# A third pair's score rows placed by TensorE instead of through DRAM, with new engine orders

## The diff under test

Pair 2 joins the pairs that TensorE places; pair 3 alone still goes through DRAM. Besides, all five engines get new orders. The code of the steps is the same.

```diff
-PLACED = (0, 1,)
+PLACED = (0, 1, 2,)
...
     "SP": """
         load_x.0 load_consts.0 load_decay.0 load_lin_qk.0 load_x.1 load_lin.0 load_wlin.0 load_x.2
-        load_cross.0 load_band.0 load_mix.0 load_pick.0 load_had.0 load_x.3 load_ffn.0 load_ones.0 store1.2
-        store2.2 store3.2 store1.3 store2.3 load_rows.2 store3.3 rows_m.0 load_rows.3 rows_m.1 rows_m.2
-        load_gate.0 rows_m.3 load_gate.1 load_gate.2 load_gate.3 store_y.0 store_y.1 store_y.2 store_y.3""",
+        load_cross.0 load_band.0 load_mix.0 load_had.0 load_x.3 load_ffn.0 load_ones.0 load_pick.0 store1.3
+        store2.3 rows_m.0 store3.3 load_rows.3 rows_m.1 rows_m.2 load_gate.0 load_gate.1 load_gate.2
+        load_gate.3 rows_m.3 store_y.0 store_y.1 store_y.2 store_y.3""",
     "PE": """
...
-        place.0.0@0 den_t.3@7 v.1@4 qk.1@6 place.0.1@0 lin_out.3@5 qk.2@4 max.0.0@0 less1.1 max.0.1@2 less1.2
-        less2.1 max.0.2@0 less2.2 qk.3@7 max.0.3@2 max.0.4@4 less1.3 up_w.0@6 place.1.0@0 less2.3 warm.2@6
-        place.1.1@0 max.1.0@4 m_t.0@6 max.1.1@0 max.1.2@2 max.1.3@4 max.1.4@0 max.2.0@2 max.2.1@4 v.2@7
-        prob.0.0@0 v.3@6 prob.0.1@2 max.2.2@0 m_t.1@7 pv.0.0 prob.0.2@4 max.2.3@2 pv.0.1 prob.0.3@0 pv.0.2
...
+        qk.0@2 den_t.2@3 lin_out.1@0 less1.0 v.0@1 lin_out.2@5 less2.0 den.3@7 mix_bias.0@4 v.1@6 place.0.0@0
+        den_t.3@5 qk.1@7 place.0.1@0 lin_out.3@4 v.2@6 max.0.0@0 qk.2@5 max.0.1@2 less1.1 max.0.2@0 less1.2
+        less2.1 max.0.3@2 qk.3@4 max.0.4@0 less2.2 warm.2@7 less1.3 place.1.0@0 v.3@7 less2.3 m_t.0@6
+        max.1.0@2 max.1.1@0 place.1.1@4 place.2.0@0 max.1.2@4 prob.0.0@0 max.1.3@2 prob.0.1@4 max.1.4@0 pv.0.0
+        prob.0.2@2 pv.0.1 prob.0.3@4 max.2.0@0 pv.0.2 m_t.1@7 prob.0.4@2 pv.0.3 max.2.1@4 w_mean.0@7
+        place.2.1@0 pv.0.4 max.2.2@4 max.2.3@0 prob.1.0@2 att2.0@7 max.2.4@4 prob.1.1@2 pv.1.0 prob.1.2@0
+        pv.1.1 prob.1.3@2 max.3.0@4 prob.1.4@0 m_t.2@7 max.3.1@2 pv.1.2 max.3.2@4 pv.1.3 max.3.3@2 pv.1.4
...
     "ACT": """
...
-        sum_weights.0 sum_weights.1 exp_lin.3 part1.0 spread_v.0 part2.0 raise_weights.0 part3.0
-        round_weights.0 keep_lo.0.0 spread_v.1 part1.1 keep_lo.0.1 part1.2 part2.1 part2.2 part3.1 part3.2
-        part1.3 part2.3 keep_up.0 keep_lo.1.0 part3.3 keep_lo.1.1 keep_m.0 spread_v.2 exp.0.0 spread_v.3
...
+        copy_xn1_t.3 sum_weights.1 exp_lin.3 part1.0 part2.0 spread_v.0 part3.0 spread_v.1 keep_lo.0.0 part1.1
+        keep_lo.0.1 part1.2 part2.1 part2.2 part3.1 part1.3 part2.3 spread_v.2 keep_lo.1.0 keep_m.0 spread_v.3
+        part3.2 part3.3 keep_lo.1.1 keep_lo.2.0 exp.0.0 exp.0.1 exp.0.2 exp.0.3 keep_m.1 exp.0.4 keep_lo.2.1
+        copy_att2.0 raise_weights.0 exp.1.0 round_weights.0 exp.1.1 exp.1.2 exp.1.3 keep_m.2 exp.1.4
+        raise_weights.1 copy_att2.1 copy_att2_t.0 exp.2.0 relu_mix.0 exp.2.1 exp.2.2 keep_m.3 exp.2.3
+        copy_att2_t.1 exp.2.4 copy_x2_t.0 relu_mix.1 copy_att2.2 keep_up.0 exp.3.0 exp.3.1 copy_x2_t.1
+        exp.3.2 exp.3.3 copy_att2_t.2 exp.3.4 relu_mix.2 round1.0 copy_att2.3 lower_q1.0 round_weights.1
+        round1.1 copy_x2_t.2 relu_up.0 copy_att2_t.3 square.0 lower_q1.1 relu_mix.3 keep_down.0 relu_up.1
...
     "DVE": """
...
-        max.0.2 clip_weights.0 max.0.3 max.0.4 keep_hi.1.0 combine_max.0 parts_m.0 keep_hi.1.1 max.1.0 max.1.1
-        max.1.2 max.1.3 max.1.4 combine_max.1 max.2.0 parts_m.1 max.2.1 max.2.2 max.2.3 max.2.4 combine_max.2
...
+        combine_max.0 parts_m.0 keep_hi.1.0 max.1.0 max.1.1 keep_hi.1.1 keep_hi.2.0 max.1.2 max.1.3 max.1.4
+        combine_max.1 parts_m.1 max.2.0 max.2.1 keep_hi.2.1 scale_weights.0 max.2.2 max.2.3 divide2.0 max.2.4
...
```

More of the change, by code:

```diff
@@ L60 @@
+        store2.3 rows_m.0 store3.3 load_rows.3 rows_m.1 rows_m.2 load_gate.0 load_gate.1 load_gate.2
+        load_gate.3 rows_m.3 store_y.0 store_y.1 store_y.2 store_y.3""",
     "PE": """
-        warm.0@7 xn1_t.0@6 warm.1@5 lin_qk.0@4 lin_v.0@3 xn1_t.1@2 lin_qk.1@1 xn1_t.2@0 lin_v.1@7 den.0@6
-        lin_qk.2@5 den_t.0@2 lin_v.2@4 lin_out.0@3 xn1_t.3@0 den.1@1 mix_bias.0@7 lin_qk.3@6 den.2@2 lin_v.3@5
-        qk.0@4 v.0@3 den_t.1@0 less1.0 w_mean.0@7 den_t.2@1 lin_out.1@2 less2.0 den.3@6 lin_out.2@5
@@ L64 @@
-        place.0.0@0 den_t.3@7 v.1@4 qk.1@6 place.0.1@0 lin_out.3@5 qk.2@4 max.0.0@0 less1.1 max.0.1@2 less1.2
-        less2.1 max.0.2@0 less2.2 qk.3@7 max.0.3@2 max.0.4@4 less1.3 up_w.0@6 place.1.0@0 less2.3 warm.2@6
-        place.1.1@0 max.1.0@4 m_t.0@6 max.1.1@0 max.1.2@2 max.1.3@4 max.1.4@0 max.2.0@2 max.2.1@4 v.2@7
-        prob.0.0@0 v.3@6 prob.0.1@2 max.2.2@0 m_t.1@7 pv.0.0 prob.0.2@4 max.2.3@2 pv.0.1 prob.0.3@0 pv.0.2
-        max.2.4@4 prob.0.4@2 pv.0.3 max.3.0@0 prob.1.0@4 pv.0.4 prob.1.1@2 max.3.1@0 prob.1.2@4 pv.1.0 m_t.2@7
@@ L69 @@
[L69 to L73, removed]
@@ L74 @@
-        q1_t.1@3 up.1@4 ct.3@5 q1_t.2@2 had2.0@6 x2_t.3@7 up.2@0 had1.3@3 had2.1@1 q2_t.0@4 q1_t.3@5 down.0@2
-        up.3@7 had2.2@0 q2_t.1@6 down.1@3 q2_t.2@4 had2.3@5 down.2@1 q2_t.3@2 down.3@7""",
-    "ACT": """
-        exp_decay.0 copy_xn1_t.0 exp_lin.0 copy_xn1_t.1 exp_lin.1 copy_xn1_t.2 exp_lin.2 copy_xn1_t.3
-        sum_weights.0 sum_weights.1 exp_lin.3 part1.0 spread_v.0 part2.0 raise_weights.0 part3.0
-        round_weights.0 keep_lo.0.0 spread_v.1 part1.1 keep_lo.0.1 part1.2 part2.1 part2.2 part3.1 part3.2
-        part1.3 part2.3 keep_up.0 keep_lo.1.0 part3.3 keep_lo.1.1 keep_m.0 spread_v.2 exp.0.0 spread_v.3
[L81 to L87, removed]
@@ new lines @@
+        warm.0@7 xn1_t.0@6 warm.1@5 lin_qk.0@4 lin_v.0@3 xn1_t.1@2 lin_qk.1@1 xn1_t.2@0 lin_v.1@7 lin_qk.2@6
+        den.0@5 lin_v.2@2 den_t.0@4 xn1_t.3@3 den.1@0 lin_out.0@1 lin_qk.3@7 den.2@5 lin_v.3@6 den_t.1@4
+        qk.0@2 den_t.2@3 lin_out.1@0 less1.0 v.0@1 lin_out.2@5 less2.0 den.3@7 mix_bias.0@4 v.1@6 place.0.0@0
+        den_t.3@5 qk.1@7 place.0.1@0 lin_out.3@4 v.2@6 max.0.0@0 qk.2@5 max.0.1@2 less1.1 max.0.2@0 less1.2
+        less2.1 max.0.3@2 qk.3@4 max.0.4@0 less2.2 warm.2@7 less1.3 place.1.0@0 v.3@7 less2.3 m_t.0@6
@@ new lines @@
+        max.1.0@2 max.1.1@0 place.1.1@4 place.2.0@0 max.1.2@4 prob.0.0@0 max.1.3@2 prob.0.1@4 max.1.4@0 pv.0.0
+        prob.0.2@2 pv.0.1 prob.0.3@4 max.2.0@0 pv.0.2 m_t.1@7 prob.0.4@2 pv.0.3 max.2.1@4 w_mean.0@7
+        place.2.1@0 pv.0.4 max.2.2@4 max.2.3@0 prob.1.0@2 att2.0@7 max.2.4@4 prob.1.1@2 pv.1.0 prob.1.2@0
+        pv.1.1 prob.1.3@2 max.3.0@4 prob.1.4@0 m_t.2@7 max.3.1@2 pv.1.2 max.3.2@4 pv.1.3 max.3.3@2 pv.1.4
+        max.3.4@0 att2_t.0@7 att2.1@5 prob.2.0@2 mix.0@4 prob.2.1@0 att2_t.1@7 prob.2.2@2 pv.2.0 m_t.3@5
@@ new lines @@
+        ct.0@4 pv.2.1 prob.2.3@0 pv.2.2 prob.2.4@2 x2_t.0@5 pv.2.3 mix.1@4 pv.2.4 had1.0@7 up_w.0@5
+        prob.3.0@0 ct.1@4 prob.3.1@2 att2.2@5 x2_t.1@4 pv.3.0 prob.3.2@0 pv.3.1 prob.3.3@2 att2_t.2@5 pv.3.2
+        prob.3.4@0 pv.3.3 mix.2@4 had1.1@3 pv.3.4 q1_t.0@2 ct.2@5 att2.3@1 up.0@0 x2_t.2@4 att2_t.3@7
+        q1_t.1@6 had1.2@2 mix.3@5 down_w.0@1 up.1@3 ct.3@4 had2.0@0 q1_t.2@7 x2_t.3@6 up.2@5 had1.3@1
+        had2.1@3 q2_t.0@4 q1_t.3@2 down.0@7 up.3@6 q2_t.1@5 had2.2@0 down.1@1 had2.3@4 q2_t.2@2 down.2@3
@@ new lines @@
+        q2_t.3@7 down.3@6""",
+    "ACT": """
+        exp_decay.0 copy_xn1_t.0 exp_lin.0 copy_xn1_t.1 exp_lin.1 copy_xn1_t.2 exp_lin.2 sum_weights.0
+        copy_xn1_t.3 sum_weights.1 exp_lin.3 part1.0 part2.0 spread_v.0 part3.0 spread_v.1 keep_lo.0.0 part1.1
[6 more added lines that the diff above has]
+        round1.1 copy_x2_t.2 relu_up.0 copy_att2_t.3 square.0 lower_q1.1 relu_mix.3 keep_down.0 relu_up.1
+        round1.2 square.1 lower_q1.2 copy_x2_t.3 relu_up.2 round2.0 square.2 round1.3 lower_q2.0 lower_q1.3
+        round2.1 relu_up.3 square.3 lower_q2.1 round2.2 lower_q2.2 round2.3 lower_q2.3""",
@@ L88 @@
     "DVE": """
         zero_warm.0 set_consts.0 stats1.0 set_decay.0 set_ident_b.0 norm1.0 stats1.1 norm1.1 stats1.2 phi.0
[L90 to L93, removed]
@@ L94 @@
-        max.0.2 clip_weights.0 max.0.3 max.0.4 keep_hi.1.0 combine_max.0 parts_m.0 keep_hi.1.1 max.1.0 max.1.1
-        max.1.2 max.1.3 max.1.4 combine_max.1 max.2.0 parts_m.1 max.2.1 max.2.2 max.2.3 max.2.4 combine_max.2
-        max.3.0 parts_m.2 max.3.1 max.3.2 max.3.3 divide2.0 max.3.4 combine_max.3 parts_m.3 divide2.1
-        clip_weights.1 residual2.0 stats3.0 divide2.2 scales1.0 residual2.1 stats3.1 residual2.2 stats3.2
-        divide2.3 scales1.1 differences1.0 scales1.2 differences2.0 residual2.3 stats3.3 differences1.1
@@ L99 @@
-        scales2.0 differences2.1 scales1.3 differences1.2 scales2.1 differences2.2 output.0 scales2.2
-        differences1.3 differences2.3 output.1 scales2.3 output.2 output.3""",
+        set_bias.0 times_v.0 norm1.2 set_band.0 scan.0 stats1.3 phi.1 times_v.1 norm1.3 scan.1 invert.0 phi.2
+        divide.0 times_v.2 invert.1 scan.2 residual1.0 stats2.0 invert.2 norm2.0 phi.3 divide.1 times_v.3
+        scan.3 divide.2 residual1.1 stats2.1 residual1.2 norm2.1 invert.3 set_mix_bias.0 stats2.2 keep_hi.0.0
@@ new lines @@
```

(14 more changed lines are left out.)

## What the kernel has to compute

```python
def _L0_xattn_ref(mask, encodings, w_in, b_in, w_out, b_out, w_ct, b_ct, local_size):
    ...
    x = jnp.transpose(mask, (0, 2, 1))
    qkv = x @ w_in.T + b_in
    q, k, v = jnp.split(qkv, 3, axis=-1)
    ...
    scores = jnp.einsum('bqhd,bkhd->bhqk', q, k) / jnp.sqrt(jnp.asarray(d, q.dtype))
    idx = jnp.arange(t)
    band = jnp.abs(idx[:, None] - idx[None, :]) <= local_size
    ...
    scores = jnp.where(band[None, None], scores, neg)
    attn = jax.nn.softmax(scores, axis=-1)
    o = jnp.einsum('bhqk,bkhd->bqhd', attn, v).reshape(n, t, e)
    o = o @ w_out.T + b_out
    o = jnp.transpose(o, (0, 2, 1))
    y = jax.nn.relu(o) * encodings
    out = jnp.einsum('nit,io->not', y, w_ct) + b_ct[None, :, None]
    return out
...
x = x + _L0_attn_ref(_layernorm(x, axis=-1), L0_attn_w_qkv, L0_attn_w_out, L0_attn_decay_param)
x = x + _L0_xattn_ref(_layernorm(x, axis=-1), ctx_2048, L0_xattn_w_in, ..., 64)
x = x + _L0_ffn_ref(_layernorm(x, axis=-1), L0_ffn_w_up, L0_ffn_w_down)
```

## Baseline

| what | before |
|---|---|
| time, median of 3 runs | 124.64 us (124.3 to 125.02) |
| profiled execution, its own time | 124.74 us |
| its span, slowest core | 123.0 us (cores 119.8 to 123.0) |
| busy: TensorE, VectorE, ScalarE, GpSimd | 102.5, 84.2, 69.1, 28.2 us |
| mean granted clock of TensorE, slowest core | 0.949 |
| copies of placed rows: ScalarE, VectorE | 1114 ns and 1283 ns each, 4 of each |

### Profiler output for the unedited kernel

The page is one execution under the profiler, slowest core; times in us unless marked ns, Lnnn a source line. Parts: engine busy times, 40 slices in busy tenths (PEclk is TensorE's granted clock), DMA queues, the critical chain, the costliest instruction groups (busy, mean ns, idle before and its releaser), DMA issues.

```text
span 123.0 us, 3948 instructions; the slowest of 8 cores (119.8 to 123.0 us)
## 1 busy us (share of the span) xinstructions
PE 102.5 (83%) x1608; PEld 74.6 (61%) x1608; DVE 84.2 (69%) x232; ACT 69.1 (56%) x112; POOL 28.2 (23%) x45
## 2 busy tenths in 40 slices
PE   6699995999999978607979999999999996886721
PEld 2148984797766644406857767667666765665520
DVE  3505999999889999995435977625160798996521
ACT  4012302557976767000746865899968688768240
POOL 5495333354211000000000000020110445722300
PEclk9999999999999999955589999999999999999996
DMA  2799992000000735794800001000500000001111
GB/s 62 131 254 310 232 271 103 8 0 0 5 0 0 221 98 156 152 153 103 159 9 14 5 6 44 11 0 11 128 10 5 0 0 0 0 3 43 43 48 43
DMA packets 9891, 8.73 MB, mean 71 GB/s; under 512 B 1926, under 2 KB 8582, under 8 KB 9874
## 3 DMA queue, kind: packets, MB, share of 16 engines
q1 hardware_dynamic: 9874, 8.48, 27.7%
HBM read 6.24 MB, written 2.10 MB: 68 GB/s over the span
## 4 chain that ended last, share of the span: by engine, by line
PE 46%; DVE 18%; DMA 10%; issue 6%; SPq 6%; POOL 5%; ACT 5%; POOLq 0%; ACTq 0%
PE banks L569 42%; DMA qk_mov<-qk_rows 6%; PE banks L573 4%; SPq L518 4%; POOL v_aug L1432 3%; DMA decay_in<-in_decay 2%; DVE top L1381 2%; DVE sums L1225 2%; SPq L550 2%; DMA qk_mov<-m_kept 2%; ACT probs L923 1%; DVE stats L1176 1%; ACT q_h L923 1%; DVE lin L1204 1%; DVE x L1328 1%
## 5 line engine op out<-in xcount | busy, mean ns | idle before, releaser
L1269 DVE TENSOR_REDUCE blk_max<-banks 128x16 f32<-128x1024 f32 x20 | 23.8, 1220 | 7.9 <-PE banks L569 7.7
L923 ACT ACTIVATE probs<-banks 128x1024 f32<-128x1024 f32 x20 | 20.5, 1030 | 7.3 <-PE banks L569 6.8
L569 PE MATMUL banks<-qk_mov 51*64 51x128 bf16 (+3 forms) x512 | 17.5, 247 | 5.6 <-DMA qk_mov<-qk_rows 3.6
L569 PEld LDWEIGHTS banks<-qk_mov 51*64 51x64 bf16 (+1 forms) x512 | 10.1, 111 | 11.8 <-DVE blk_max L1269 5.3
L569 PE MATMUL banks<-band,ident_b 64*64 64x192 bf16 (+2 forms) x288 | 13.9, 249 | 0.8 <-issue 0.8
L569 PE MATMUL banks<-probs,v_aug 128*32 128x128 f32 (+1 forms) x256 | 14.3, 307 | 0.0
L1477 POOL TENSOR_TENSOR gated<-mixed,gate 128x256 f32<-128x256 f32 x4 | 2.9, 730 | 49.6 <-ACT mixed L923 47.1
L569 PE MATMUL banks<-xn_t,wqkv 128*128 128x128 f32 x96 | 12.4, 280 | 0.2 <-ACT xn_t L923 0.2
L569 PEld LDWEIGHTS banks<-xn_t,wqkv 128*128 128x128 f32 x96 | 11.3, 192 | 1.1 <-issue 0.7
L569 PEld LDWEIGHTS banks<-probs,v_aug 128*32 128x32 f32 x256 | 9.0, 108 | 3.1 <-issue 1.0
L1445 POOL TENSOR_TENSOR rstd<-var_eps,minus_half 128x1 f32<-128x1 f32 x12 | 6.7, 562 | 16.5 <-DVE var_eps L1179 16.4
(11 more groups left out here) (140 smaller groups left out, 202.2 us busy)
## 6 DMA issues: line engine op xcount, KB each, us to landing
qk_mov<-qk_rows SPq DMA_DIRECT2D x4, 384.0 KB, 6.2
qk_rows<-qk_parts SPq DMA_DIRECT2D x4, 192.0 KB, 3.9
qk_rows<-qk_parts SPq DMA_DIRECT2D x6, 128.0 KB, 2.5
x_in<-in_x SPq DMA_DIRECT2D x4, 128.0 KB, 6.3
wqkv<-in_w_qkv SPq DMA_DIRECT2D x1, 512.0 KB, 6.1
w_raw<-in_w_up SPq DMA_DIRECT2D x1, 512.0 KB, 7.0
w_raw<-in_w_down SPq DMA_DIRECT2D x1, 512.0 KB, 9.3
gate<-in_ctx SPq DMA_DIRECT2D x4, 128.0 KB, 2.7
```

The source lines that it names most:

```text
L569: return nc.tensor.matmul(out, lhsT=lhsT, rhs=rhs, start=start, stop=stop, skip_group_check=not check)
L923: return nc.scalar.activation(out, in_, func, **kw)
L1269: v.tensor_reduce(out, pair_of("max", p, j)[:].rearrange("p r (w t) -> p r w t", t=BLK), AX.X, ALU.max).then_inc(unit_max_done, 1)
```

## A guess before measuring

The kernel was taken as bound by pair 2's detour through DRAM, with TensorE idle until its rows land. 124.64 - 3.6 (idle) - 2.0 (low clock) + 1.7 (placing) = 120.7 us, range 118.0 to 124.2 us.

## On the chip

The kernel now needs 3.8% more time.

The changed kernel takes 130.56 us (median of 4 runs, 128.67 to 131.05) against 124.47 us before (124.08 to 125.02): the ratio is 1.0381, with a 95% interval of 1.0277 to 1.0485. It is 3.8% slower where 3% faster was forecast. Two of these four runs, the profiled one of 130.9 us among them, fell in a slower state that executions of any kernel can fall into; all ratios here leave such runs out, and what is read from that profile is read on all eight cores and again in undisturbed profiles.

The account below looks back on a forecast made before the run.

Parts of the forecast that it names:

- let pair 3 keep its load of rows at no price: Pair 3 stays on the DRAM detour; its scores are wanted late, so its rows should be there; no cost counted.
- The detour costs 3.6 us of idle time and 2 us of low clock: Pair 2's rows through DRAM: TensorE idle about 3.6 us, then an estimated 2 us of low clock; both would go.
- The placing adds 1.7 us and the copies fit in: Pair 2: two TensorE placements of 0.84 us add 1.7 us; VectorE and ScalarE copies expected to fit in 56 to 62 us.
- The strongest way to the other side: Pair 3's first score unit precedes its rows; gap and low clock return, giving 126.3 us; slower by over 0.5%: 0.08.
- The move of the weight rounding and of the weights' copies to the end: ScalarE work moved towards the end, where waits are tight; counted as nothing, only widening the range.

## Review

### Why the prediction was wrong

**The main cause: TensorE's instructions came late.** The forecast let pair 3 keep its load of rows at no price, because those rows are wanted late; this is the step that failed, and it cost most. In the changed kernel the load of pair 3's rows (768 KB, the DMA queues 94% busy) runs just when TensorE goes through its short score matmuls. No instruction packet moves until it is all but over, and TensorE stands still for 2.4 to 3.8 us inside a unit on all eight cores; on six of them the granted clock then falls to 0.63 to 0.90 over 62 to 76 us. With these rows filled early from a constant instead (pair 3's scores left out), the idle time was at most 0.72 us, the clock in that window was 1.00 on every core, and the time fell from 1.038 to 1.005 of the kernel before. With the load moved some 10 us later, the idle time moved with it (2.6 to 4.0 us at about 71 us) and the time stayed at 1.032. That makes 3.3% of about 124.5 us, some 4.1 us (2.6 to 5.6 by the two intervals), for the late instructions and the low clock together. The two cores of the changed kernel whose clock stayed up in that window had 2.4 and 2.9 us of idle time and the two shortest attention stages, 59.8 and 60.2 us; the other six took 61.4 to 63.7 us. With the load moved later the two cores with the shortest idle time, 2.62 us, kept 1.00 in that window as well, and the other six had 0.76 to 0.90.

The Trainium skill, "Runtime: NRT & Kernel Launch", section "Instruction fetch mechanics", says that instructions are refilled in blocks of 16 KiB over a DMA queue while the block before runs, and that this is mostly hidden. The page of this profile has 13 such packets with 0.21 MB, so 16 KB each, which agrees; hidden but for at most 0.72 us they are in the run with the rows filled early, and not in the changed kernel (3.81 us on core 2), so for this kernel the measurement differs.

The sign stood already in the trace of the kernel before. TensorE on core 2:

```profile
59.58 0.22 PE L569 MATMUL banks<-band,ident_b 64*64 64x128 bf16 x3
61.12 0.29 PE L569 MATMUL banks<-band,ident_b 64*64 64x128 bf16 x5 [1.32 <-issue]
```

This stop, too, is inside a unit, and the one instruction packet of 58 to 60 us came on that core as the load of pair 3's rows ran out. Seven of the eight cores stopped before this same instruction, for 0.50 to 1.54 us. The forecast did not ask what the load did there.

**"The detour costs 3.6 us of idle time and 2 us of low clock": the size was wrong.** The detour is pair 2's way through DRAM and back. 3.62 us was the wait of the slowest core in one execution; the other seven waited 0.64 to 1.92 us. And most of the low clock did not come from that wait. With the rows of pairs 2 and 3 filled early in the old kernel (the stores to DRAM stayed), nothing waited for rows, yet the clock was still 0.74 in 49 to 62 us on seven of eight cores. Before it was 0.74 on six, and 0.63 on the two cores that had waited longest. A second wait stood behind the first: TensorE waited 2.1 to 2.8 us by core for VectorE's block maxima, against 1.5 to 1.6 us before. The whole detour was worth 2.0 us (ratio 0.984; 0.5 to 3.5 us by its interval), not 5.6.

**"The placing adds 1.7 us and the copies fit in": the copies did not fit.** The placing is the two matmul groups that set pair 2's rows in place instead; VectorE and ScalarE then copy the result from PSUM. The forecast looked for free VectorE time in 56 to 62 us. In the changed kernel VectorE makes pair 2's first copy between 51 and 56 us and the second from 65 us on; placed in the old orders, both fall between 49 and 56 us, where VectorE was already busy for 6.32 of 7.00 us. There the two copies of 1.28 us stand between the block maxima, TensorE's waits for copies came to 3.2 us on every core against 0.63 us before, and the kernel took 1.0045 of the old time. Against the 0.984 without the detour that is 2.05%, some 2.6 us for the placing where 1.7 were forecast; by the two intervals it is 1 to 4 us, so that the size is open and only the waits are shown. It eats the 2.0 us that the detour was worth. In the new orders, with pair 3's rows filled early, the waits for copies were 2.2 to 2.6 us by core. How much of the price there is the copies' own stays open: with pair 2's copies made small, the one core that stood still for only 0.85 us had an attention stage of 57.2 us, and with the copies in full and pair 3's rows filled early it was 56.7 to 58.3 us by core.

**The strongest way to the other side named the right load and the wrong wait.** It was that pair 3's scores reach TensorE before their rows. They did not have to wait: the rows' load ended at about 58 to 61 us and the first pair 3 unit ran long after (77.67 us on the slowest core). The load cost time by what it kept out of the queues. The 126.3 us given for that way counted a hole and low clock like the old ones, and was some 3 us short (1.0381 of 124.47 us is 129.2 us).

**The move of the weight rounding and of the weights' copies to the end cost nothing that shows there.** What follows the attention stage took 26.4 to 26.9 us before and 26.2 to 26.6 us after.

The terms add up: -2.0 us for the detour, +2.6 us for the placing, +4.1 us for late instructions and low clock, together +4.7 us, and 3.8% of 124.5 us is 4.7 us. The sum proves less than it seems to. The first two terms together are the 1.0045 of pair 2 placed in the old orders, the third starts from the 1.005 of the new orders with pair 3's rows filled early, and the sum closes because these two are alike. What the new orders are worth by themselves was not measured.

### What to carry to other kernels

- A large transfer can hold up an engine that doesn't use it, by keeping the engine's own instructions waiting (2.4 to 3.8 us here). Idle time named "issue" in the middle of a group without a semaphore, at the same instruction on all cores, is the sign; look at the DMA queues in the few us before the engine goes on for an instruction packet that comes only as a transfer ends.
- A transfer's slack is not only the time until its data are wanted. Ask as well what else the queues have to carry while it runs, above all for an engine in a stretch of many short instructions.
- A wait is sized on all cores, not on the profiled one alone; ask which wait stands behind it. Work moved to another engine is checked in the window in which it will stand.

### What the runs showed of the hardware

- The instruction packet that came 3 us later in the changed kernel than with pair 3's rows not loaded back let TensorE go on 2.9 us later (core 2). TensorE went on some 2.6 to 2.9 us after its packet moved, on the one core read closely in each of three runs: packet in 59.2 to 59.4 us and TensorE at 61.97 us in the changed kernel, 56.2 to 56.4 and 59.06 us with these rows not loaded back, 68.0 to 68.2 and 70.82 us with them loaded later.
- The wait is not bound to happen: with pair 2's copies made small, one core of eight got its packet in the middle of the load, was idle for 0.85 us and ended at 120.9 us, against 124.2 to 127.9 us for the others. What holds the packet back, which is on another queue (q8) than the rows (q1), no run here shows; it stays open.
- While GpSimd filled rows (3.65 us for 96 rows of 8 KB), a VectorE normalization lasted until the fill ended: 1.99 us instead of 0.41. A block maximum that VectorE read from PSUM during the same fill took its usual 1.22 us. The Trainium skill, "Advanced Engine Details and Errata", section "VectorE Performance Modes", says that VectorE's second SBUF port is shared with GpSimd, so that GpSimd instructions and VectorE instructions that use two ports can block each other. The 1.99 us fit this; that the normalization uses two ports no run here shows.
